# A graph convolution's last target tile of 53 nodes: from a dense product to a sum over fetched rows, in eight of nine hops

## The chip, the cores and the metric

The kernel runs on one core of a Trainium2 chip. The metric is the device time of one execution in microseconds (us), as the median of several runs.

## The reference

Three graph convolutions, each with three hops over the same graph, then a residual and a layer norm. There are 3,125 nodes with 256 features and 50,000 edges, sorted by target.

```python
def _tagconv(x, src, dst, norm, W, b):
    out = x @ W[0]
    h = x
    for k in range(1, K + 1):          # K = 3
        msg = norm[:, None] * h[src]
        h = jax.ops.segment_sum(msg, dst, num_segments=x.shape[0])
        out = out + h @ W[k]
    return out + b
...
h = jax.nn.relu(_tagconv(x, src, dst, norm, W1, b1))
h = jax.nn.relu(_tagconv(h, src, dst, norm, W2, b2))
x = _layernorm(x + _tagconv(h, src, dst, norm, W3, b3))
```

## The kernel before

Each layer is worked from the inside out: V3 = h W3, then V2 = A V3 + h W2, V1 = A V2 + h W1 and the output A V1 + h W0, so that a hop (L, k) is one sum over the edges plus a projection. The nodes are 25 tiles of 128, the last of 53; V has two float16 halves of 256 columns, a value and its remainder. In every hop the 19 first target tiles are dense: 25 matmuls of a block of the edge-count matrix A8 (fp8) against V, which stays in the chip's memory. Target tiles 19 to 23 are gathered: V is also stored to vh in HBM, GpSimd (POOL) fetches 128 rows at a time by an indirect DMA into one of 24 slots of GB, 18 fetches per tile, and five steps of four matmuls, each into its own 32 of the 128 target rows, add them with the one-hot matrix SG. Tile 24, the last, was dense too, with a float16 matrix AT of 64 columns: 24 pairs of matmuls and one more, values into rows 0 to 63 and remainders into rows 64 to 127. The table STEPS says after which dense tile a gathered tile's steps come; a hop's fetches start when all rows of the hop before are stored, and a fetch into a used slot waits until TensorE has read it.

Of the kernel before, what the change touches and what calls it, by code (L numbers as in the profile page):

```python
# [5 lines left out]
P = 128  # L6
N = 3125
E = 50000
F = 256
NT = 25  # L10
# [8 lines left out]
TD = 19  # L19
ND = TD * P  # L20
DENSE = [*range(TD), NT - 1]
# [19 lines left out]
NR = NE + NTB  # L41
NHOP = 2 * (NT - 1 - TD)
NGA = NHOP * PF
NST = GV * (NT - 1 - TD)
WG = WIN // GRAN
FULL = (GV - 1) * WG
NSLOT, NFIRST = 24, 16
# [16 lines left out]
SPREAD = 17  # L64
RULED = 24
OUTSIDE = 4096.0
LAST = {4: 5, 8: 10, 11: 15, 15: 20, 18: 25}
MEANWHILE = (6, 8, 14)
LATER = (0, 2, 5, 9, 10, 15)
AHEAD = 4  # L70
# [27 lines left out]
    return P if t < NT - 1 else TAIL  # L98


def schedule():

    out = [("T", 0, 0), ("T", 0, 1)]
    for t in range(NT):
        if t + 2 < NT:
            out.append(("T", 0, t + 2))
        out.append(("P", 0, 3, t))
    for L in range(3):
        for k in (2, 1, 0):
            done, at, turned, fresh = [], 0, 0, []  # L110
            steps = FIRST if (L, k) == (0, 2) else LAST if (L, k) == (2, 0) else STEPS
            for i, t in enumerate(DENSE):
                out.append(("P", L, k, t))
                if k == 0 and L < 2:
                    out += [("P", L + 1, 3, c) for c in fresh]
                    fresh = done[turned:]
                    out += [("T", L + 1, c) for c in fresh]
                    turned = len(done)
                done.append(t)
                for s in range(at, steps.get(i, at)):  # L120
                    out.append(("G", L, k, s))
                    if last_step(s):
                        out.append(("P", L, k, tile_of(s)))
                        done.append(tile_of(s))
                        assert s == steps[i] - 1
                at = steps.get(i, at)
        if L < 2:
            out += [("P", L + 1, 3, c) for c in fresh]
            out += [(*what, c) for what in (("T", L + 1), ("P", L + 1, 3)) for c in done[turned:]]
    return out  # L130


def tile_of(s):

    return TD + s // GV


def last_step(s):

    return s % GV == GV - 1  # L140


def window(g, v):

    return g * GV + (v if g % PG == 0 else (v + 1) % GV)


def fetches(s):

    v, g = s % GV, P // GH * (s // GV)  # L150
    d = PF * (g // PG) + P // GH * v
    if v < GV - 1:
        return [(d + j, window(g + j, v)) for j in range(P // GH)]
    return [(d + j, window(g + PG * j, v)) for j in range(P // (GH * PG))]


def multiplied(s):

    v, g = s % GV, P // GH * (s // GV)
    share = PG if last_step(s) else 1  # L160
    d = PF * (g // PG) + P // GH * v
    return [(d + j // share, window(g + j, v)) for j in range(P // GH)]


def ring():

    slots, use, before = list(range(NFIRST)), {}, {}
    out = []
    for n in range(9 * NGA):
        if n == NGA:  # L170
            slots = list(range(NFIRST, NSLOT)) + slots
        b = slots.pop(0)
        slots.append(b)
        use[b] = use.get(b, 0) + 1
        out.append((b, use[b], before.get(b)))
        before[b] = n
    return out


# [222 lines left out]
def trailing(sched, empty, split):  # L402

    out = []
    held = None
    waiting = []

    def ends():
        return [("V",) + it[1:] for it in waiting]

    for it in sched:
        if it[0] == "G":
            continue
        if it[0] == "T":
            out.append(it)
            continue
        L, k, t = it[1:]  # L420
        if k == 2 and held:
            out.append(held)
            held = None
        if (L, k) == (0, 2):
            if t in DENSE:
                gs = [("B", gi) for gi in groups_of(DENSE.index(t) + 1)]
                out += gs[:empty] + waiting + gs[empty:split] + ends() + gs[split:] + [("A", DENSE.index(t))]
                waiting = []
            waiting.append(it)
            continue  # L430
        if waiting:
            out += waiting + ends()
            waiting = []
        out.append(it)
        if held:
            out.append(held)
        held = ("V",) + it[1:] if k > 0 else None
        if held and (L, k) != (0, 3):
            out.append(held)
            held = None  # L440
    return out


def bass_tag_gnn_layernorm(nc, x, table, heads, edges, Ws, bs, vd, vh, out):
# [14 lines left out]
                v_no[it[1:]] = len(v_no)  # L459
            n_of[it[1:]] = len([key for key in n_of if key[:2] == it[1:3]])  # L460
    p_of = {e: key for key, e in pe_no.items()}
    step_of = {d: st for st in range(NST) for d, _ in fetches(st)}
    RING = ring()
    HOPS = [(L, k) for L in range(3) for k in (2, 1, 0)]
    for L, k in HOPS:
        for st in range(NST):
            if last_step(st):
                free_of[(L, k, st)] = ("s_ps", pe_no[(L, k, tile_of(st))] + 1)
    order = {(L, k): sorted(range(NT), key=lambda t: pe_no[(L, k, t)]) for L in range(3) for k in range(4)}
# [2 lines left out]
    with ExitStack() as ctx:  # L472
# [82 lines left out]
        bank_of, free, user = {}, [0, 1, 2, 5, 6], {}  # L555
        for e, (L, k, t) in p_of.items():
            few = (L, k) == (0, 2) or (L, k) == (0, 3) and t >= NT - 4
            if (L, k, t) == (0, 2, 0) or k < 3 and t not in DENSE:
                b = 7
            else:  # L560
                b = next(i for i in free if not few or i < 5)
                free.remove(b)
                free.append(b)
            bank_of[e] = b
            before = [f for f in range(e) if bank_of[f] == b]
            if before:
                user[e] = before[-1]
# [119 lines left out]
        def _(pool):  # L687
# [129 lines left out]
            for h, (L, k) in enumerate(HOPS):  # L817
                pool.wait_ge(s_vd[vbuf[(L, k + 1)]], 16 * (NT + 1) * (h // 2 + 1))
                was = None
                for st in range(NST):  # L820
                    for d, p in fetches(st):
                        slot, _, before = RING[NGA * h + d]
                        if before is not None:
                            hop, earlier = divmod(before, NGA)
                            key = (*HOPS[hop], step_of[earlier])
                            if key != was:
                                name, count = free_of[key]
                                pool.wait_ge(S[name], count)
                            was = key
                        pool.indirect_dma_start(GB[:, slot, :], None, vh[vbuf[(L, k + 1)]][:, :],  # L830
                                                bass.IndirectOffsetOnAxis(ap=KS[:, p:p + 1], axis=0))\
                            .then_inc(s_gb[slot], 16)
# [136 lines left out]
        def _(pe):  # L969
# [103 lines left out]

            def gather(L, k, st):

                t, h = tile_of(st), HOPS.index((L, k))
                e = pe_no[(L, k, t)]
                acc = bank[7]
                if st == 0 or last_step(st - 1):
                    emptied(p_of[user[e]])  # L1080
                    project(L, k, t, acc)
                for j, (d, p) in enumerate(multiplied(st)):
                    if h == 0:
                        pe.wait_ge(S["s_s5"], 3 + p // SGW)
                    slot, use, _ = RING[NGA * h + d]
                    pe.wait_ge(s_gb[slot], 16 * use)
                    mm = pe.matmul(acc[GH * j:GH * j + GH, :], SG[:, p, :], GB[:, slot, :], start=False,  # L1087
                                   stop=last_step(st), skip_group_check=True)
                mm.then_inc(S["s_ps" if last_step(st) else "s_gm"], 1)

            def work(it, within={}):
# [19 lines left out]
                    return  # L1111
                _, L, k, t = it
                e = pe_no[(L, k, t)]
                if k < 3 and t not in DENSE:
                    reckon(L, k, t)
                    return
                if (L, k, t) == (0, 3, 0):
# [64 lines left out]
            within, hop_over = {}, False  # L1182
            for it in SCHED:
                k, t = (3, it[2]) if it[0] == "T" else it[2:]
                hop_over = (k, t) == (0, NT - 2) if k < 3 else hop_over
                if k == 3 and it[1] == 0 and t >= AHEAD + 2 * (it[0] == "T"):
                    within.setdefault(t - AHEAD - 2 * (it[0] == "T"), []).append(it)
                elif k == 3 and it[1] > 0 and hop_over:
# [14 lines left out]
        def _(dve):  # L1203
# [106 lines left out]
            def dl_(ins):  # L1310
                nonlocal nd
                nd += 1
                ins.then_inc(S["s_dd"], 1)
                dve.wait_ge(S["s_dd"], nd)
# [65 lines left out]
            def verdict_maxima():  # L1380
# [3 lines left out]
                                      ALU.max))  # L1384
                dl_(dve.tensor_copy(chk[:, 12:15], stat[:, 12 * NT:12 * NT + 3]))
                dl_(dve.tensor_reduce(chk[:, 15:16], dg[:, 0, :], AX.X, ALU.add))
                n = NHOP * PW
                kd, inside = KD[:, 0:n], t1[:, 0, 0:n]
                dl_(dve.tensor_scalar(inside, kd, 0.0, None, ALU.is_ge))
                dl_(dve.scalar_tensor_tensor(t1[:, 0, P:P + n], kd, float(GH), inside, ALU.is_lt, ALU.mult))  # L1390
                dl_(dve.tensor_reduce(chk[:, 32:33], t1[:, 0, P:P + n], AX.X, ALU.add))
                dl_(dve.tensor_reduce(chk[:, 33:34], dg[:, 0, 0:TD], AX.X, ALU.add))
                dl_(dve.tensor_tensor(chk[:, 33:34], chk[:, 33:34], dg[:, 0, NT - 1:NT], ALU.add))
                dl_(dve.tensor_tensor(chk[:, 22:23], chk[:, 32:33], chk[:, 33:34], ALU.add))
                dl_(dve.tensor_reduce(chk[:, 17:18], ast[:, :], AX.X, ALU.max))
                dve.tensor_scalar(chk[:, 16:17], chk[:, 17:18], AMAX, None, ALU.is_ge).then_inc(S["s_ck"], 1)
# [182 lines left out]
```

## Time and profile before

| | |
|---|---|
| time, median of 3 runs | 1787.33 us (1784.09 to 1787.64) |
| the profiled execution: time, span | 1781.26 us, 1779.5 us |
| TensorE (PE) busy, x7597 | 1414.5 us, 79% of the span |
| VectorE (DVE), ScalarE (ACT), GpSimd (POOL) busy | 636.8, 358.8, 816.2 us |
| mean granted TensorE clock | 0.871 of full speed |
| chain that ended last | PE 71%, issue 18%, DVE 5% |
| dense matmuls L1158, x4104 | 1066.6 us busy, 222.2 us of "issue" before them |
| tail matmuls L1136 and L1138, x216 each | 27.3 and 27.4 us busy |
| gather matmuls L1087, x900 | 58.5 us busy |
| indirect fetches L830, x810 | 776.5 us busy; idle before 925.3, of it 532.2 for L1087 |

Busy time is a share of an engine's span; the chain is followed back from the last instruction, and "issue" in it is time in which the engine waited for nothing that the profile shows.

### The profile page before, as it was taken

What the parts mean: (1) busy time and instruction counts of PE and PEld (TensorE: products, weight loads), DVE (VectorE), ACT (ScalarE), POOL (GpSimd) and SP (SyncE); (2) the same over time, 40 slices, a digit from 0 to 9 for tenths busy, and PEclk for the clock granted to TensorE, in tenths of its full rate; (3) what the DMA queues carried; (4) which work ended last, traced back from release to release, by engine and by line L of the source; (5) the groups of instructions that cost most, each with busy time, mean ns of one, the idle gap of its engine ahead of it and who ended that gap; (6) DMA issues with size and microseconds to landing.
All of it is one profiled execution on the core that took longest, in us unless ns stands there. A gap on an engine that the chain in (4) does not pass through costs nothing.

```text
span 1779.5 us, 19821 instructions
## 1 busy us (share of the span) xinstructions
PE 1414.5 (79%) x7597; PEld 650.5 (37%) x7597; DVE 636.8 (36%) x1623; ACT 358.8 (20%) x863; POOL 816.2 (46%) x909
## 2 busy tenths in 40 slices
PE   5888887878777797879787977879678967896677
PEld 4544443334233342324232433334233423342223
DVE  7754432323233343223222323334223322333334
ACT  6654431101011120111110111112011101111112
POOL 7544445463534425544545344542544454444442
PEclk9898988888888898879887988889878988898879
DMA  4322223332222223322333222222322332233332
GB/s 141 117 75 69 69 78 96 95 100 69 79 69 68 77 64 94 90 86 81 101 93 89 70 73 73 83 74 62 97 80 75 92 89 83 79 95 95 104 89 67
DMA packets 86045, 150.42 MB, mean 85 GB/s; under 512 B 18200, under 2 KB 59831, under 8 KB 85944
## 3 DMA queue, kind: packets, MB, share of 16 engines
q0 software_dynamic: 39184, 107.00, 21.3%
q1 hardware_dynamic: 46760, 42.08, 7.3%
q8 instruction: 63, 1.03, 0.2%
q14 instruction: 38, 0.31, 0.1%
HBM read 116.90 MB, written 32.10 MB: 84 GB/s over the span
## 4 chain that ended last, share of the span: by engine, by line
PE 71%; issue 18%; DVE 5%; another core or an unknown queue 4%; ACT 2%; POOL 0%; DMA 0%; DVEq 0%; POOLq 0%
PE pb L1158 53%; PE pb L1068 7%; PE pb L1070 4%; PE pb L1087 3%; PE pb L987 2%; PE pb L1136 1%; PE pb L1163 1%; DVE pb L1500 1%; ACT A L873 1%; DVE gT L1449 1%; DVE V L1471 1%; PE pb L1108 0%; ACT t L953 0%; DVE stat L1364 0%
## 5 line engine op out<-in xcount | busy, mean ns | idle before, releaser
L1158 PE MATMUL pb<-V,A 128*128 128x512 f16 x4104 | 1066.6, 404 | 226.9 <-issue 222.2
L830 POOL DMA_INDIRECT GB<-vh,KS x810 | 776.5, 959 | 925.3 <-PE pb L1087 532.2
L1158 PEld LDWEIGHTS pb<-V,A 128*128 128x128 fp8e4 x4104 | 408.3, 101 | 783.2 <-issue 405.9
L1500 DVE SCALAR_TENSOR_TENSOR pb<-pb,cst,t 128x256 f32<-128x256 f32 (+1 forms) x225 | 110.2, 490 | 680.6 <-ACT t L953 507.4
L953 ACT ACTIVATE t<-pb,cst 128x256 f32<-128x256 f32 (+1 forms) x250 | 118.3, 473 | 866.8 <-remote 610.8
L1068 PE MATMUL pb<-Whl,gT 128*128 128x512 f16 x576 | 221.5, 408 | 35.3 <-issue 24.7
L1070 PE MATMUL pb<-Whl,gT 128*128 128x256 f16 x576 | 165.4, 287 | 33.5 <-issue 33.1
L1471 DVE SCALAR_TENSOR_TENSOR V<-V,pb 128x256 f16<-128x256 f16 (+1 forms) x225 | 94.1, 420 | 94.7 <-ACT V L927 79.5
L927 ACT ACTIVATE V<-pb 128x256 f16<-128x256 f32 (+1 forms) x225 | 85.7, 383 | 129.9 <-DVE pb L1500 118.2
L1068 PEld LDWEIGHTS pb<-Whl,gT 128*128 128x128 f16 x576 | 58.9, 102 | 129.7 <-issue 82.5
L1505 DVE SCALAR_TENSOR_TENSOR w<-bb,cst,t 128x256 f32<-128x256 f32 (+1 forms) x50 | 24.1, 482 | 189.3 <-ACT t L953 136.5
L1364 DVE TENSOR_REDUCE stat<-V 128x1 f32<-128x256 f16 x225 | 91.4, 412 | 0.2
L873 ACT ACTIVATE A<-pb 128x500 fp8e4<-128x500 f32 x122 | 70.3, 588 | 67.5 <-PE pb L987 47.5
L1491 DVE TENSOR_REDUCE ast<-A 128x1 f32<-128x610 uint8 x100 | 77.8, 778 | 0.0
L987 PE MATMUL pb<-GB,Whl 128*128 128x125 f16 x499 | 52.6, 232 | 30.9 <-ACT A L873 21.7
L1070 PEld LDWEIGHTS pb<-Whl,gT 128*128 128x128 f16 x576 | 59.1, 103 | 46.0 <-issue 36.9
L953 ACT ACTIVATE t<-pb 128x256 f32<-128x256 f32 (+1 forms) x50 | 19.2, 384 | 224.3 <-PE pb L1070 75.9
L987 PEld LDWEIGHTS pb<-GB,Whl 128*128 128x128 f16 x499 | 40.0, 104 | 65.2 <-ACT A L873 33.6
L1087 PE MATMUL pb<-GB,SG 128*32 128x512 f16 x900 | 58.5, 385 | 0.0
L1163 PE MATMUL pb<-V,A 128*128 128x256 f16 x171 | 48.9, 286 | 6.2 <-issue 6.2
L1524 DVE SCALAR_TENSOR_TENSOR g<-pb,cst,t 128x256 f32<-128x256 f32 (+1 forms) x25 | 12.1, 482 | 101.4 <-ACT t L953 76.5
L1343 DVE TENSOR_TENSOR Whl<-Whl,GB 128x1024 f16<-128x1024 f16 x63 | 43.3, 687 | 11.9 <-PE pb L987 6.2
(194 smaller groups left out, 608.8 us busy)
## 6 DMA issues: line engine op xcount, KB each, us to landing
vh<-V SPq DMA_DIRECT2D x216, 128.0 KB
GB<-vh,KS POOLq DMA_INDIRECT x810
xr<-in_x SPq DMA_DIRECT2D x24, 128.0 KB
out<-g SPq DMA_DIRECT2D x24, 128.0 KB
xr<-in_W SPq DMA_DIRECT2D x16, 128.0 KB
V<-in_x SPq DMA_DIRECT2D x4, 384.0 KB, 6.5
V<-in_x SPq DMA_DIRECT2D x3, 512.0 KB, 5.1
V<-in_W SPq DMA_DIRECT2D x2, 512.0 KB, 4.6
```

Of the source, the lines that this page charges most:

```text
L830: pool.indirect_dma_start(GB[:, slot, :], None, vh[vbuf[(L, k + 1)]][:, :], bass.IndirectOffsetOnAxis(ap=KS[:, p:p + 1], axis=0))\
L873: act.activation(to.rearrange("p a (g w) -> p a g w", w=GD), BB[gi % 2][:, 0:n * KEYS].rearrange("p (g a w) -> p a g w", a=NT, w=GD), ACT. ...
L927: act.activation(V[vbuf[(L, k)]][0:r, t, 0:F], PB[e][0:r, 0:F], ACT.Copy, scale=1.0 / SC).then_inc(S["s_a2"], 1)
L953: act.activation(t1[0:r, e % RB, :], lo, ACT.Copy, scale=sc).then_inc(S["s_a1"], 1)
L987: mm = pe.matmul(BB[gi % 2][:, k * KEYS:(k + 1) * KEYS], OB[:, b % NO, vis % BV // VL, :, vis % VL], OK[:, b % NO, vis % BV // VL, :, vis ...
L1068: pe.matmul(acc[:, :], gT[:, t, c, 0, :], Whl[:, L % 2, c, k, :], start=(c == 0), stop=False, skip_group_check=True)
L1070: mm = pe.matmul(acc[:, F:512], gT[:, t, c, 1, :], Whl[:, L % 2, c, k, 0:F], start=False, stop=(k == 3 and c == 1), skip_group_check=True)
L1087: mm = pe.matmul(acc[GH * j:GH * j + GH, :], SG[:, p, :], GB[:, slot, :], start=False, stop=last_step(st), skip_group_check=True)
L1158: mm = pe.matmul(acc[:, :], A8[:, a, t * P:(t + 1) * P], src[:, a, :], start=False, stop=(n == NT - 1), skip_group_check=True)
L1364: dve.tensor_reduce(stat[:, col:col + 1], ap, axis, ALU.max, apply_absolute_value=True).then_inc(S["s_st"], 1)
L1471: dve.scalar_tensor_tensor(lo, vb[0:r, t, 0:F], -SC, hi, ALU.mult, ALU.add).then_inc(S["s_v"], 1)
L1500: dve.scalar_tensor_tensor(hi, hi, cst[0:r, 1, t:t + 1], lt, ALU.mult, ALU.add).then_inc(S["s_d1"], 1)
```

## The change

In the eight hops after the first (LONG) tile 24 leaves the dense list and becomes a sixth gathered tile. It has 53 targets, so two groups of 32 targets suffice: nine fetches rather than 18, and five steps of four matmuls, each 256 columns wide; a fetched row's value half goes to target rows 0 to 63 and its remainder half to rows 64 to 127, each in a quarter of 32. It is the first gathered tile of a hop, after dense tile 2, and the gathered tiles 19 to 23 follow after tiles 5, 8, 12, 15 and 18; in the last hop it is the very last work, after dense tile 18 and behind tile 23 after dense tile 17. The first hop stays as it was. The slots of GB are given out in the new order. Left out of the diff below: small edits of bookkeeping (which tiles count as dense when PSUM banks are given out, which tile ends a hop, the check of the edge count).

```diff
--- before.py
+++ after.py
@@ -41,7 +41,8 @@
 NR = NE + NTB
 NHOP = 2 * (NT - 1 - TD)
 NGA = NHOP * PF
-NST = GV * (NT - 1 - TD)
+NST = GV * (NT - TD)
+LONG = ((0, 1), (0, 0), (1, 2), (1, 1), (1, 0), (2, 2), (2, 1), (2, 0))
 WG = WIN // GRAN
 FULL = (GV - 1) * WG
 NSLOT, NFIRST = 24, 16
@@ -64,7 +65,8 @@
 SPREAD = 17
 RULED = 24
 OUTSIDE = 4096.0
-LAST = {4: 5, 8: 10, 11: 15, 15: 20, 18: 25}
+LONGER = {2: 5, 5: 10, 8: 15, 12: 20, 15: 25, 18: 30}
+LAST = {4: 5, 7: 10, 10: 15, 14: 20, 17: 25, 18: 30}
 MEANWHILE = (6, 8, 14)
 LATER = (0, 2, 5, 9, 10, 15)
 AHEAD = 4
@@ -98,6 +100,19 @@
     return P if t < NT - 1 else TAIL
 
 
+def dense(L, k):
+
+    return DENSE[:TD] if (L, k) in LONG else DENSE
+
+
+def sequence(L, k):
+
+    most, last = [*range(NST - GV)], [*range(NST - GV, NST)]
+    if (L, k) == (2, 0):
+        return most + last
+    return last + most if (L, k) in LONG else most
+
+
 def schedule():
 
     out = [("T", 0, 0), ("T", 0, 1)]
@@ -108,8 +123,8 @@
     for L in range(3):
         for k in (2, 1, 0):
             done, at, turned, fresh = [], 0, 0, []
-            steps = FIRST if (L, k) == (0, 2) else LAST if (L, k) == (2, 0) else STEPS
-            for i, t in enumerate(DENSE):
+            steps = FIRST if (L, k) == (0, 2) else LAST if (L, k) == (2, 0) else LONGER if (L, k) in LONG else STEPS
+            for i, t in enumerate(dense(L, k)):
                 out.append(("P", L, k, t))
                 if k == 0 and L < 2:
                     out += [("P", L + 1, 3, c) for c in fresh]
@@ -117,12 +132,11 @@
                     out += [("T", L + 1, c) for c in fresh]
                     turned = len(done)
                 done.append(t)
-                for s in range(at, steps.get(i, at)):
+                for s in sequence(L, k)[at:steps.get(i, at)]:
                     out.append(("G", L, k, s))
                     if last_step(s):
                         out.append(("P", L, k, tile_of(s)))
                         done.append(tile_of(s))
-                        assert s == steps[i] - 1
                 at = steps.get(i, at)
         if L < 2:
             out += [("P", L + 1, 3, c) for c in fresh]
@@ -148,32 +162,42 @@
 def fetches(s):
 
     v, g = s % GV, P // GH * (s // GV)
-    d = PF * (g // PG) + P // GH * v
+    q = P // GH if tile_of(s) < NT - 1 else PG
+    d = PF * (g // PG) + q * v
     if v < GV - 1:
-        return [(d + j, window(g + j, v)) for j in range(P // GH)]
-    return [(d + j, window(g + PG * j, v)) for j in range(P // (GH * PG))]
+        return [(d + j, window(g + j, v)) for j in range(q)]
+    return [(d + j, window(g + PG * j, v)) for j in range(q // PG)]
 
 
 def multiplied(s):
 
     v, g = s % GV, P // GH * (s // GV)
+    q = P // GH if tile_of(s) < NT - 1 else PG
     share = PG if last_step(s) else 1
-    d = PF * (g // PG) + P // GH * v
-    return [(d + j // share, window(g + j, v)) for j in range(P // GH)]
-
-
-def ring():
+    d = PF * (g // PG) + q * v
+    return [(d + j // share, window(g + j, v)) for j in range(q)]
+
+
+def fetched(L, k):
+
+    hops = [(a, b) for a in range(3) for b in (2, 1, 0)]
+    before = hops[:hops.index((L, k))]
+    return NGA * len(before) + PF * sum(hop in LONG for hop in before)
+
+
+def ring(sched):
 
     slots, use, before = list(range(NFIRST)), {}, {}
-    out = []
-    for n in range(9 * NGA):
-        if n == NGA:
+    out = {}
+    for L, k, s in (it[1:] for it in sched if it[0] == "G"):
+        if (L, k) == (0, 1) and len(slots) == NFIRST:
             slots = list(range(NFIRST, NSLOT)) + slots
-        b = slots.pop(0)
-        slots.append(b)
-        use[b] = use.get(b, 0) + 1
-        out.append((b, use[b], before.get(b)))
-        before[b] = n
+        for d, _ in fetches(s):
+            b = slots.pop(0)
+            slots.append(b)
+            use[b] = use.get(b, 0) + 1
+            out[fetched(L, k) + d] = (b, use[b], before.get(b))
+            before[b] = (L, k, s)
     return out
 
 
@@ -422,7 +446,7 @@
             out.append(held)
             held = None
         if (L, k) == (0, 2):
-            if t in DENSE:
+            if t in dense(L, k):
                 gs = [("B", gi) for gi in groups_of(DENSE.index(t) + 1)]
                 out += gs[:empty] + waiting + gs[empty:split] + ends() + gs[split:] + [("A", DENSE.index(t))]
                 waiting = []
@@ -817,16 +840,13 @@
             for h, (L, k) in enumerate(HOPS):
                 pool.wait_ge(s_vd[vbuf[(L, k + 1)]], 16 * (NT + 1) * (h // 2 + 1))
                 was = None
-                for st in range(NST):
+                for st in (it[3] for it in SCHED if it[:3] == ("G", L, k)):
                     for d, p in fetches(st):
-                        slot, _, before = RING[NGA * h + d]
-                        if before is not None:
-                            hop, earlier = divmod(before, NGA)
-                            key = (*HOPS[hop], step_of[earlier])
-                            if key != was:
-                                name, count = free_of[key]
-                                pool.wait_ge(S[name], count)
-                            was = key
+                        slot, _, before = RING[fetched(L, k) + d]
+                        if before not in (None, was):
+                            name, count = free_of[before]
+                            pool.wait_ge(S[name], count)
+                        was = before
                         pool.indirect_dma_start(GB[:, slot, :], None, vh[vbuf[(L, k + 1)]][:, :],
                                                 bass.IndirectOffsetOnAxis(ap=KS[:, p:p + 1], axis=0))\
                             .then_inc(s_gb[slot], 16)
@@ -1073,17 +1093,26 @@
 
             def gather(L, k, st):
 
-                t, h = tile_of(st), HOPS.index((L, k))
+                t = tile_of(st)
                 e = pe_no[(L, k, t)]
                 acc = bank[7]
                 if st == 0 or last_step(st - 1):
                     emptied(p_of[user[e]])
-                    project(L, k, t, acc)
+                    if t == NT - 1:
+                        tail(L, k, acc)
+                    else:
+                        project(L, k, t, acc)
                 for j, (d, p) in enumerate(multiplied(st)):
-                    if h == 0:
+                    if (L, k) == (0, 2):
                         pe.wait_ge(S["s_s5"], 3 + p // SGW)
-                    slot, use, _ = RING[NGA * h + d]
+                    slot, use, _ = RING[fetched(L, k) + d]
                     pe.wait_ge(s_gb[slot], 16 * use)
+                    if t == NT - 1:
+                        for m in range(2):
+                            at = HALF * m + GH * j
+                            mm = pe.matmul(acc[at:at + GH, 0:F], SG[:, p, :], GB[:, slot, F * m:F * (m + 1)],
+                                           start=False, stop=last_step(st), skip_group_check=True)
+                        continue
                     mm = pe.matmul(acc[GH * j:GH * j + GH, :], SG[:, p, :], GB[:, slot, :], start=False,
                                    stop=last_step(st), skip_group_check=True)
                 mm.then_inc(S["s_ps" if last_step(st) else "s_gm"], 1)
@@ -1111,7 +1140,7 @@
                     return
                 _, L, k, t = it
                 e = pe_no[(L, k, t)]
-                if k < 3 and t not in DENSE:
+                if k < 3 and t not in dense(L, k):
                     reckon(L, k, t)
                     return
                 if (L, k, t) == (0, 3, 0):
...
```

## Rows read from the trace of the kernel before

**Rows 1.** Timeline of PE, end of a hop: start, us, engine, instruction.
```profile
645.85 0.30 PE L1056 MATMUL pb<-Whl,gT 128*64 128x256 f16 x1
...
649.03 0.39 PE L1068 MATMUL pb<-Whl,gT 128*128 128x512 f16 x1
...
650.65 1.26 PE L1087 MATMUL pb<-GB,SG 128*32 128x512 f16 x20
```

**Rows 2.** Stretches: us, busy of PE, PEld, DVE, ACT, POOL, PEclk, DMA.
```profile
830.00:1010.00 180.00, 146.78 (x722) 62.02 (x718) 51.10 (x108) 27.12 (x66) 85.57 (x90) 0.86 0.31 90
900.00:905.00 5.00, 2.64 (x5) 0.46 (x6) 0.00 (x0) 0.00 (x0) 2.86 (x4) 0.50 0.38 106
```

**Rows 3.** Timelines of POOL and PE, start of a hop: dense tiles 1 and 2 end.
```profile
836.87 0.95 POOL L830 DMA_INDIRECT GB<-vh,KS  x1 [15.61 <-DMA vh<-V]
...
846.90 0.94 POOL L830 DMA_INDIRECT GB<-vh,KS  x1 [0.30 <-issue]
...
844.23 0.27 PE L1163 MATMUL pb<-V,A 128*128 128x256 f16 x1
...
850.17 0.27 PE L1163 MATMUL pb<-V,A 128*128 128x256 f16 x1
```

More of the change, by code:

```diff
@@ L461, in bass_tag_gnn_layernorm @@
     p_of = {e: key for key, e in pe_no.items()}
-    step_of = {d: st for st in range(NST) for d, _ in fetches(st)}
-    RING = ring()
+    RING = ring(SCHED)
     HOPS = [(L, k) for L in range(3) for k in (2, 1, 0)]
     for L, k in HOPS:
-        for st in range(NST):
+        for st in range(NST if (L, k) in LONG else NST - GV):
             if last_step(st):
@@ L557, in bass_tag_gnn_layernorm @@
             few = (L, k) == (0, 2) or (L, k) == (0, 3) and t >= NT - 4
-            if (L, k, t) == (0, 2, 0) or k < 3 and t not in DENSE:
+            if (L, k, t) == (0, 2, 0) or k < 3 and t not in dense(L, k):
                 b = 7
@@ L819, in _ @@
                 was = None
-                for st in range(NST):
+                for st in (it[3] for it in SCHED if it[:3] == ("G", L, k)):
                     for d, p in fetches(st):
-                        slot, _, before = RING[NGA * h + d]
-                        if before is not None:
-                            hop, earlier = divmod(before, NGA)
-                            key = (*HOPS[hop], step_of[earlier])
-                            if key != was:
-                                name, count = free_of[key]
-                                pool.wait_ge(S[name], count)
-                            was = key
+                        slot, _, before = RING[fetched(L, k) + d]
[3 more added lines that the diff above has]
+                        was = before
                         pool.indirect_dma_start(GB[:, slot, :], None, vh[vbuf[(L, k + 1)]][:, :],
@@ L1184, in _ @@
                 k, t = (3, it[2]) if it[0] == "T" else it[2:]
-                hop_over = (k, t) == (0, NT - 2) if k < 3 else hop_over
+                if it[0] == "P" and k < 3:
+                    hop_over = k == 0 and t == order[(it[1], 0)][-1]
                 if k == 3 and it[1] == 0 and t >= AHEAD + 2 * (it[0] == "T"):
@@ L1386, in verdict_maxima @@
                 dl_(dve.tensor_reduce(chk[:, 15:16], dg[:, 0, :], AX.X, ALU.add))
-                n = NHOP * PW
+                n = NE
                 kd, inside = KD[:, 0:n], t1[:, 0, 0:n]
@@ L1392, in verdict_maxima @@
                 dl_(dve.tensor_reduce(chk[:, 33:34], dg[:, 0, 0:TD], AX.X, ALU.add))
-                dl_(dve.tensor_tensor(chk[:, 33:34], chk[:, 33:34], dg[:, 0, NT - 1:NT], ALU.add))
                 dl_(dve.tensor_tensor(chk[:, 22:23], chk[:, 32:33], chk[:, 33:34], ALU.add))
```

## The prediction

> TensorE bounds the hops, and its clock bounds TensorE. A dense tile takes 850.17 - 844.23 = 5.94 us where nothing holds it up [rows 3], so 19 of them, the last tile and five gathers would make a hop of some 126 us; the hop between 830 and 1010 took about 180, with stretches at a granted clock of 0.50 and PE busy for half of the time [rows 2].
>
> The dense last tile takes 649.03 - 645.85 = 3.18 us [rows 1]. In its place stand its projection, about 0.45 us, and five steps of four matmuls. A step of 512 columns takes 1.26 / 5 = 0.25 us [rows 1]; with 256 columns I estimate 0.13 to 0.16, or 0.7 in all, and 1.2 with the projection. So a hop loses 2.0 us of TensorE. In the last hop I count nothing: its work on dense tile 18 now stands close before the end. Seven hops give 14 us at full clock. If the slow stretches shrink in proportion to the work (180 / 126), they give 20 us.
>
> Against it stand nine fetches more per hop, at 10.03 / 8 = 1.25 us each. The ninth is issued at 846.90 and the tile is wanted near 851, so it just arrives [rows 3]; the 27th would be issued near 869.5, and the sixth dense tile ends near 870 at full clock, later with a slow stretch. In hops that open a layer I expect waits of about 2 us, partly given back by the clock. The likeliest sum is -16 us.
>
> It ends slower if these two waits cost 3 us in every hop on top of a sixth burst of gather matmuls that brings the clock down earlier: 8 x 3 us against the 14 gained gives about 1797 us.
>
> I predict 1771 us, with a range of 1753 to 1788; the chance of faster is 0.79, of no change 0.07, of slower 0.14.

## The result and the profile after

Ten runs of the changed kernel have a median of 1811.94 us (1798.46 to 1819.76), ten of the kernel before beside it 1783.3 us. The ratio is 1.0155, with a 95% interval of 1.0126 to 1.0185: the kernel became slower. The profiled execution spans 1808.4 us, at a mean granted clock of 0.864.

From the page of the kernel after, the head and three of the costliest groups (line, engine, tiles, count | busy us, mean ns | idle us before, releaser):

```profile
span 1808.4 us, 19428 instructions
...
PE 1408.1 (78%) x7365; PEld 637.8 (35%) x7365; DVE 637.0 (35%) x1622; ACT 358.9 (20%) x863; POOL 885.2 (49%) x981
...
L850 POOL DMA_INDIRECT GB<-vh,KS x882 | 846.2, 959 | 893.1 <-PE pb L1116 476.2
L1187 PE MATMUL pb<-V,A 128*128 128x512 f16 x4104 | 1051.4, 402 | 178.0 <-issue 174.2
...
L1113 PE MATMUL pb<-GB,SG 128*32 128x256 f16 x160 | 28.1, 318 | 76.1 <-issue 75.1
```

TensorE has less to do (1408.1 us where it had 1414.5) and yet the span is 29 us longer. The new line L1113, the tail's gather matmuls, stands out: 28.1 us busy and 76.1 us of idle time before them, 104 us for 160 matmuls. By the timeline that is 19 to 21 us in each of five hops, 2.4 and 2.8 us in the two hops that open a layer and 0.73 us in the last. Of the idle time the table of waits gives 1.0 us to a fetch and 75.1 us to "issue", which is no wait that the profile shows.

The timeline of PE after dense tile 2 of a hop, what answers to [rows 1]; in brackets the idle time before:

```profile
860.32 0.27 PE L1192 MATMUL pb<-V,A 128*128 128x256 f16 x1
860.52 0.30 PE L1076 MATMUL pb<-Whl,gT 128*64 128x256 f16 x1
...
861.08 0.35 PE L1113 MATMUL pb<-GB,SG 128*32 128x256 f16 x3
861.86 0.27 PE L1113 MATMUL pb<-GB,SG 128*32 128x256 f16 x1 [0.43 <-issue]
863.25 0.27 PE L1113 MATMUL pb<-GB,SG 128*32 128x256 f16 x1 [1.13 <-issue]
...
877.37 0.37 PE L1113 MATMUL pb<-GB,SG 128*32 128x256 f16 x1 [1.72 <-issue]
...
880.87 0.41 PE L1113 MATMUL pb<-GB,SG 128*32 128x256 f16 x3 [0.31 <-issue]
881.21 0.61 PE L1088 MATMUL pb<-Whl,gT 128*128 128x512 f16 x1
```

From its projection to the next tile's the tail takes 881.21 - 860.52 = 20.7 us here, where the dense tail took 3.18 us [rows 1]. Its matmuls pass one at a time, about one in 1 us.

What answers to [rows 2] (busy of PE, PEld, DVE, ACT, POOL; PEclk, DMA share, GB/s):

```profile
830.00:1010.00 180.00, 143.75 (x697) 61.08 (x696) 51.21 (x108) 26.74 (x66) 93.91 (x99) 0.87 0.33 96
861.00:882.00 21.00, 6.05 (x25) 2.01 (x24) 0.49 (x1) 0.49 (x2) 12.79 (x14) 0.63 0.30 87
```

What answers to [rows 3], the timeline of POOL at this hop's start: the first fetch, the ninth, the 24th, and the first after a pause.

```profile
847.00 0.94 POOL L850 DMA_INDIRECT GB<-vh,KS  x1 [12.28 <-DMA vh<-V]
...
857.01 0.95 POOL L850 DMA_INDIRECT GB<-vh,KS  x1 [0.30 <-issue]
...
875.80 0.94 POOL L850 DMA_INDIRECT GB<-vh,KS  x1 [0.30 <-issue]
881.30 0.95 POOL L850 DMA_INDIRECT GB<-vh,KS  x1 [4.55 <-PE pb L1113]
```

The fetches arrived as forecast: the ninth was issued at 857.01 and the tail began at 861.08. But read beside the timeline of PE these lines tell something else. Call a slow stretch the time from the first gap of more than 0.2 us on PE until the last such gap is over and the granted clock is back at full speed. Here it opens at 861.4, 14.4 us after the run of 24 fetches began, and ends at 883.5, 6.8 us after it ended (876.74). In the kernel before, the hop of [rows 3] began its run of 24 at 836.87 and had its slow stretch from 852.2 to 874.4, on dense tile 3. Every run of 18 or 24 fetches from the second hop on in both traces has a slow stretch that opens 11.6 to 16.8 us after the run began; with one exception (a run of 24 behind which eight more fetches follow after only 3 us) it closes 5 to 9 us after the run ended. The change's separate runs of nine have none of their own.

### The profile page after: what moved, and what is told of

It reads as the page before. It is cut to its first block, busy times and chain, and to the rows that moved or that the text cites. A ratio compares the mean times of both kernels' runs of the same rounds, so it can differ in the third digit from the quotient of the medians.

```text
span 1808.4 us, 19428 instructions
## 1 busy us (share of the span) xinstructions
PE 1408.1 (78%) x7365; PEld 637.8 (35%) x7365; DVE 637.0 (35%) x1622; ACT 358.9 (20%) x863; POOL 885.2 (49%) x981
## 4 chain that ended last, share of the span: by engine, by line
PE 68%; issue 18%; another core or an unknown queue 5%; DVE 4%; ACT 2%; POOL 1%; DMA 0%; DVEq 0%; POOLq 0%; ACTq 0%
PE pb L1187 50%; PE pb L1088 7%; PE pb L1090 4%; PE pb L1116 3%; PE pb L1007 2%; PE pb L1113 1%; PE pb L1192 1%; DVE pb L1529 1%; DVE gT L1478 1%; ACT A L893 1%; DVE V L1500 1%; ACT t L973 1%; PE pb L1137 0%; POOL GB L850 0%
## 5 line engine op out<-in xcount | busy, mean ns | idle before, releaser
L850 POOL DMA_INDIRECT GB<-vh,KS x882 | 846.2, 959 | 893.1 <-PE pb L1116 476.2
L1187 PE MATMUL pb<-V,A 128*128 128x512 f16 x4104 | 1051.4, 402 | 178.0 <-issue 174.2
L1113 PE MATMUL pb<-GB,SG 128*32 128x256 f16 x160 | 28.1, 318 | 76.1 <-issue 75.1
```

Source lines behind the costliest of these rows:

```text
L1187: mm = pe.matmul(acc[:, :], A8[:, a, t * P:(t + 1) * P], src[:, a, :], start=False, stop=(n == NT - 1), skip_group_check=True)
```

## The experiments

The kernel before took 1783.3 us beside the change, 1737.07 us beside the first three experiments and 1779.05 us beside the other four. Ratios are to the kernel before in the same group of runs. There is one trace of the kernel before, that beside the change; where an experiment's trace is set beside it, the two come from different groups.

**The tail after dense tile 4 instead of 2**

```diff
-LONGER = {2: 5, 5: 10, 8: 15, 12: 20, 15: 25, 18: 30}
+LONGER = {4: 5, 5: 10, 8: 15, 12: 20, 15: 25, 18: 30}
```

Expected: 

> The changed kernel with one number moved: in its seven hops with the early tail, the tail's five steps come after dense tile 4 instead of dense tile 2; the fetches, their order, and all matmuls stay. Theory (the slow stretch of TensorE that opens some 18 us into a hop lets through about twenty matmuls in 20 us whatever their size, so twenty small gather matmuls there use up the room of twenty dense ones): the stretch falls on dense tile 3 again, the tail's twenty matmuls take about 0.7 us in at least five of the seven hops instead of 19 to 20 us, and the time comes out below that of before, near 1770 us (ratio 0.99). Rival (nine more fetches per hop and their traffic, or one more burst of gather matmuls per hop that brings a slow stretch of its own): the time stays near that of the change, 1800 us or more (ratio 1.01 or above).

Measured: 1781.42 us, ratio 1.0233 [1.0177, 1.0289]. The tail itself now runs at full speed, as the group of its matmuls and the timeline of PE show:

```profile
L1113 PE MATMUL pb<-GB,SG 128*32 128x256 f16 x160 | 5.8, 275 | 0.0
```

```profile
874.83 0.73 PE L1113 MATMUL pb<-GB,SG 128*32 128x256 f16 x20
```

Yet the kernel is no faster, so the place of the tail in a slow stretch is not the cause by itself. In the hop of that line the nine slots that the tail frees and the 18 of the next gathered tile are filled in one run of 27 fetches, from 875.41 to 909.3 on POOL's timeline, and the slow stretch after it goes from 887.9 to 916.8: 28.9 us, where it took 16.8 us in the trace of before. In the six other hops with the early tail the nine and the 18 are two runs with a pause of 2.0 to 2.4 us, and there the run of nine has a slow stretch too, of 2 to 7.5 us. The theory fell in this form; the slow time moved with the fetches.

**A dense tile in twice as many matmuls, tile 3 or tile 5**

```diff
+                        if a < NT - 1 and t == 3 and (L, k) != (0, 2):      # or t == 5
+                            for m in range(2):
+                                mm = pe.matmul(acc[:, F * m:F * (m + 1)], A8[:, a, t * P:(t + 1) * P],
+                                               src[:, a, F * m:F * (m + 1)], start=False,
+                                               stop=(n == NT - 1), skip_group_check=True)
+                            continue
                         if a < NT - 1:
```

Expected of tile 3: 

> The kernel before, with dense tile 3 of the eight later hops worked in 48 matmuls of 256 columns instead of 24 of 512: the same products and sums, twice the instructions. Tile 3 is the one on which the slow stretch falls in six of the eight hops. Theory (a slow stretch counts instructions, not columns): of some twenty matmuls that pass in a stretch each carries half the work, so about 10 x 0.216 = 2.2 us more are left over per hop, 13 us in six hops: ratio about 1.007. Rival (it counts columns or work): no change, ratio 1.000, as with tile 5 split.

Expected of tile 5: 

> The kernel before, with dense tile 5 of the eight later hops split in the same way. In the trace of before tile 5 runs at the full clock in nearly all hops. Both theories: 48 matmuls at about 0.108 us instead of 24 at 0.216 us, ratio about 1.000, within 0.003; if the split itself costs time by its added weight loads, it shows here and is taken off the split of tile 3.

Measured: tile 3 split 1756.69 us, ratio 1.0116 [1.0081, 1.0152]; tile 5 split 1772.72 us, ratio 1.0201 [1.0135, 1.0267]. The first came out in the direction of the theory but half again as large, 19.6 us where 13 were expected. The second missed: the split costs 35.7 us there although the 384 half matmuls themselves hardly wait (43.4 us busy, 0.8 us idle before). What became of it stands one tile later. Two windows tell it, each from the start of a fetch run to the first gap that PE's timeline marks, in the kernel before and with tile 5 split (us, PE busy and its matmuls, PEclk, DMA share, GB/s):

```profile
881.29:895.15 13.86, 13.86 (x77) 1.00 0.46 135
```

```profile
877.04:886.83 9.79, 9.65 (x79) 1.00 0.52 144
```

TensorE comes to its first gap after 77 and 79 matmuls (counting those under way when the run begins), not after the same time: 13.86 us when most of them are 512 columns wide, 9.79 us when 48 of them are halves. In the eight hops of the split kernel it is 53 to 75 matmuls started in 6.2 to 11.0 us before the first gap of over 0.2 us; for the same fetch run with tile 3 split instead, in the same group of runs, 67 to 80 in 13.4 to 16.8 us, and for the runs of 18 in the trace of before, 61 to 76 in 12.6 to 15.4 us. So what runs out during a fetch run is counted in matmuls rather than in time. If each added matmul costs the time of a dense one, tile 5 split should cost 8 x 24 x 0.216 = 41 us, measured 35.7; the same sum for tile 3 is twice the 19.6 us measured there, which is not explained.

**Few fetches**: the kernel before, with 2 of 18 fetches per gathered tile in the last seven hops.

```diff
+    last = [d for s in range(NST) if last_step(s) for d, _ in fetches(s)]
...
-        use[b] = use.get(b, 0) + 1
+        use[b] = use.get(b, 0) + (n < 2 * NGA or n % NGA in last)
...
+                        if h > 1 and not last_step(st):
+                            continue
                         pool.indirect_dma_start(GB[:, slot, :], None, vh[vbuf[(L, k + 1)]][:, :],
...
-                    pe.wait_ge(s_gb[slot], 16 * use)
+                    if h < 2 or last_step(st):
+                        pe.wait_ge(s_gb[slot], 16 * use)
```

Expected: 

> The kernel before with 16 of each gathered tile's 18 fetches left out in the last seven hops; all matmuls stay and sum rows that earlier fetches left. Theory C (the slow stretches are opened by the runs of fetches): they vanish from the last seven hops, which fall from some 180 us to about 130, and the time falls by 250 to 350 us, ratio 0.80 to 0.86. Rival (bursts of gather matmuls, or the dense work itself, open them): stretches of the same length some 14 us after each burst, ratio 0.98 to 1.00.

Measured, in one run: 1377.45 us, 0.774 of the kernel before. Two windows of its trace, the fifth and the sixth hop, each from the end of dense tile 18 to the next one's (columns as in [rows 2]), and the group of the gather matmuls:

```profile
709.16:835.03 125.87, 125.87 (x727) 60.57 (x726) 51.51 (x108) 27.12 (x66) 9.47 (x10) 1.00 0.15 45
835.03:978.49 143.46, 143.46 (x850) 72.96 (x848) 69.61 (x180) 33.30 (x89) 9.47 (x10) 1.00 0.10 31
```

```profile
L1091 PE MATMUL pb<-GB,SG 128*32 128x512 f16 x900 | 58.2, 381 | 0.4 <-DMA GB<-vh,KS 0.4
```

With all 900 gather matmuls and all dense ones in place, PE is busy for the whole of both hops at full clock, and all seven hops have a granted clock of 1.00. The runs of fetches open the slow stretches; bursts of gather matmuls do not. With the fetches their traffic goes too (45 GB/s in the fifth hop, where [rows 2] have 90), and TensorE's waits for them, so the run does not tell which part of a fetch does it.

**The change again, with few tail matmuls, and without the tail's fetches**

```diff
                         for m in range(2):                                  # few tail matmuls
                             at = HALF * m + GH * j
+                            if (j, m) != (1, 1):
+                                continue
```

```diff
-            use[b] = use.get(b, 0) + 1                                      # no tail fetches
+            use[b] = use.get(b, 0) + (tile_of(s) < NT - 1 or (L, k) == (0, 1))
...
+                        if tile_of(st) == NT - 1 and (L, k) != (0, 1):
+                            continue
                         pool.indirect_dma_start(GB[:, slot, :], None, vh[vbuf[(L, k + 1)]][:, :],
...
-                    pe.wait_ge(s_gb[slot], 16 * use)
+                    if t < NT - 1 or (L, k) == (0, 1):
+                        pe.wait_ge(s_gb[slot], 16 * use)
```

Expected of the change again: 

> The changed kernel itself, as the level for the next two on the same chip: ratio near 1.0155 to the kernel before.

Expected of few tail matmuls: 

> The changed kernel with 15 of the tail's 20 gather matmuls left out in each of the eight later hops (one per step stays); all fetches stay. Theory A (in five of the hops the tail's matmuls stand in the first slow stretch, which lets some twenty matmuls through whatever their size, so each keeps out a dense one of 0.216 us): 15 x 0.216 = 3.2 us less in each of five hops and about 0.5 us in the others, 16 to 18 us, a ratio 0.009 to 0.010 below that of the change itself. Theory B (the loss is that of the nine more fetches): no more than the matmuls' own time at full speed, 15 x 0.035 us x 8 = 4 us, 0.002 below the change itself.

Expected of no tail fetches: 

> The changed kernel with the tail's nine fetches left out in the last seven hops; its matmuls stay and sum rows that an earlier fetch left. Theory B (slow stretches follow the fetch runs, so the nine fetches lengthen those of the hops that open a layer and of the last hop): about 12 us in the two openers and 8 us in the last hop come back, a ratio 0.010 or more below that of the change itself, and the last hop's fetch run before the end is 12 long again, not 18. Theory A: within 0.003 of the change itself.

Measured: the change again 1814.72 us, ratio 1.0179 [1.0117, 1.0241]; with 15 of the 20 tail matmuls left out 1795.81 us, 1.01 [1.0062, 1.0137]; without the tail's fetches 1732.39 us, 0.9752 [0.97, 0.9805]. So the 15 matmuls cost 18.9 us, in sum about what theory A had, and the fetches 82.3 us, four times what theory B had. Both theories hold a part. The group of the tail's matmuls, in the change again and with 15 left out:

```profile
L1113 PE MATMUL pb<-GB,SG 128*32 128x256 f16 x160 | 27.9, 319 | 74.0 <-issue 73.0 <-DMA GB<-vh,KS 1.0
```

```profile
L1115 PE MATMUL pb<-GB,SG 128*32 128x256 f16 x40 | 9.7, 297 | 17.8 <-issue 15.4 <-DMA GB<-vh,KS 2.0
```

Why theory B was too low is seen on POOL's timeline without the tail's fetches, at the start of the fifth hop:

```profile
823.02 0.94 POOL L852 DMA_INDIRECT GB<-vh,KS  x1 [13.63 <-issue]
...
840.68 0.95 POOL L852 DMA_INDIRECT GB<-vh,KS  x1 [0.30 <-issue]
844.75 0.94 POOL L852 DMA_INDIRECT GB<-vh,KS  x1 [3.13 <-PE pb L1116]
```

Nine of the 24 slots are taken by the tail and need no fetch, so the first run is 15 long, not 24, then comes a pause and a run of nine. The slow stretch shrinks from 22 to 12 us (836.2 to 848.1). So this kernel is better than the one before not only by the tail's shorter matmuls; its first run is shorter too. It issues 819 fetches, the kernel before 810, and it is 46.7 us faster.

The hops, from the end of dense tile 18 to the next hop's, in us, worked out from the starts of each dense tile's 25th matmul in the traces; "end" is what follows tile 18 of the last hop. Hops 4 and 7 open a layer.

```
hop                         2      3      4      5      6      7      8      9    end
before                  189.9  204.9  182.3  180.5  205.7  183.9  178.7  189.1   14.5
after                   194.1  206.9  194.0  180.2  209.6  186.8  180.6  197.9   12.7
the change again        194.5  207.3  193.1  180.8  206.7  193.3  180.6  197.9   12.4
15 tail matmuls less    194.2  206.9  190.7  177.6  205.6  183.7  177.6  197.5   12.3
no tail fetches         196.8  197.9  173.9  170.7  197.6  174.8  170.3  190.6   12.6
few fetches (before)    186.9  143.5  130.8  125.9  143.5  130.8  125.9  126.2   14.3
```

From before to after, hops 2, 3, 5, 6 and 8 together lose 11.7 us, the two that open a layer 14.6 us, the last hop 8.8 us; the end gains 1.8 us and the untouched first hop 4.5 us. Each row is one trace: in the two traces of the changed kernel the seventh hop differs by 6.5 us and no other by more than 2.9 us.

## Why the prediction was wrong

The prediction was a gain of 16 us, to 1771 us; measured were 1811.94 us, 1.55% slower than before.

The main cause: some 60 to 80 matmuls into a run of indirect fetches issued one behind the other, TensorE falls to about one matmul in 1 to 2 us, with no wait that the profile shows, until mostly 5 to 9 us after the run has ended. This is called a slow stretch here. The change adds nine fetches to each of eight hops, and in five of them it puts the tail's twenty narrow matmuls into the slow stretch of the hop's first run. On one chip the kernel before took 1779.05 us and the changed kernel 1814.72 us. Without the tail's nine fetches in seven hops the changed kernel took 1732.39 us, 82.3 us less, and would have been faster than before; with 15 of the tail's 20 matmuls left out instead it took 1795.81 us, 18.9 us less. With 16 of 18 fetches of each gathered tile left out of the kernel before, and every matmul in place, its last seven hops ran at full clock and the time fell from 1779.05 to 1377.45 us.

**The slow stretches were taken for a property of the work.** The prediction let them shrink in proportion to TensorE's work ("180 / 126", 20 us instead of 14). This is the step that failed first. They follow the fetches: in the fifth hop of the changed kernel a run of 24 fetches from 847.00 to 876.74 has its slow stretch from 861.4 to 883.5. With most fetches gone from the kernel before this hop takes 125.87 us with PE busy throughout, where it had taken 180.5 us. So the 126 us that the prediction had for such a hop at full speed were right, and the 55 us above them went with the 80 of its 90 fetches that were left out.

**The nine fetches were priced as arrivals.** The prediction asked only whether they land in time, and gave them about 2 us of waiting in two hops. They did land in time: 1.0 us of waits for fetches before the tail's 160 matmuls in all. Their price lies elsewhere: leaving them out gave back 1814.72 - 1732.39 = 82.3 us for 63 fetches, 1.31 us each, about the 1.25 us that GpSimd needs to issue one. This is the cost within the new order, where leaving the nine out also makes a hop's first run 15 long instead of 24; it is no price for fetches in general, as the 560 left out of the kernel before gave back 401.6 us, 0.72 us each. Against the kernel before, the runs grew where the trace shows the loss: in the first hop of the second layer the tail's nine freed slots were refilled after a pause of only 3 us, and a slow stretch of 21 us became one of 41 (that hop took 11.7 us longer); in the last hop the fifth run has 18 fetches instead of 12, and its slow stretch takes 16 us instead of 8 (8.8 us longer). The five hops with the tail in the slow stretch lost 11.7 us together. These are differences of one trace each.

**The new tail was sized by its columns.** The prediction gave it 1.2 us, from steps of 0.13 to 0.16 us. At full speed that is right, and even a little high: moved behind dense tile 4 the twenty matmuls took 0.73 us, with 0.11 us from the start of one step to the next. Where the change puts them they stand in the slow stretch of the hop's first run in five hops, and took 104 us in eight hops: 19 to 21 us in each of five, 6 us in the other three together. The slow stretch of a hop's first run let 16 to 23 matmuls start in the kernel before, most of them 512 columns wide, and 22 to 28 in those five hops. So twenty narrow ones keep out nearly twenty dense ones of 0.216 us, some 4 us, more than the 3.18 us that the dense tail took. That one had run at full clock in the hops looked at, before the next run of fetches began. The 15 matmuls left out in eight hops gave back 18.9 us; 15 x 0.216 us in each of the five hops where they stand squarely in the stretch are 16 us. The sum fits, but the hops do not all: from the first trace of the change to the one without them the hops 4 to 8 became 2.6 to 4.0 us shorter each, while hops 2 and 3, where the tail stands in the stretch too, gained nothing. Why is open.

**The rival named was near in its size and wrong in its mechanism.** It had 1797 us by late fetches and a burst of gather matmuls that brings the clock down. All 900 gather matmuls remain in the kernel of 1377.45 us, at full clock. Nor is the tail's place alone to blame: moved to where it runs at full speed, the kernel was still 1.0233 times as long as before. The tail's refill then comes close before the next run: in one hop it joins it, 27 fetches in a row with a slow stretch of 29 us, and in six it has a slow stretch of its own, of 2 to 7.5 us.

**The clock follows, it does not lead.** In the slow stretch the gaps come first:

```profile
861.00:864.00 3.00, 0.99 (x8) 1.00 0.40 112
864.00:867.00 3.00, 0.74 (x3) 0.91 0.36 107
867.00:870.00 3.00, 0.91 (x3) 0.50 0.34 96
```

These are three windows of PE alone at the start of that slow stretch in the trace after (us, busy and matmuls, granted clock, DMA share, GB/s). In the first, PE is busy for 0.99 of 3 us at the clock of 2.4 GHz; only then does the granted clock go to its level of 1.2 GHz, and it is back at full speed at 883.5 us, after the fetch run is over (876.74) and matmuls come densely again. The Trainium skill, "TensorE: Matmul & The Clock Gate", section "Part 1: The HAM clock gate", has the array's clock fall to 1.2 GHz when the array has idled and rise to 2.4 GHz when it is kept busy; the trace agrees with that order. By that rule the low clock is a consequence of the gaps, and a kernel without them keeps 2.4 GHz, as the hops with few fetches did (granted clock 1.00).

What stays open is how a run of fetches holds back TensorE's instructions: by GpSimd's writing of descriptors, by the traffic itself or by something that both share. This was not tried. Late blocks of instructions hardly explain it: in the trace of before, the 16 KB packets of the instruction queue next to the slow stretch from 852.2 to 874.4 us start at 846.7 and 888.1 us and take 0.9 us each, and in 37 of the 40 slow stretches from the second hop on no such packet starts between the first gap and the last.

## What to carry to other kernels

Where one engine issues long runs of indirect fetches beside a TensorE-bound stage, look at POOL's and PE's timelines together before pricing a change: if gaps without a releaser begin some time after a run begins and stop after it ends, a fetch has a price even when it lands early. Here it was 0.72 us over 560 fetches left out of the kernel before and 1.31 us over the tail's 63. Count matmuls as well as columns there: a product moved into such a stretch costs by its instructions, so few wide matmuls are worth more than many narrow ones. Short runs well apart can cost less than the same fetches in one run: 24 in a row had a slow stretch of 22 us, 15 and nine parted by a pause of 3 us one of 12 us. But eight that followed 3 us behind a run of 24 lengthened its slow stretch to 41 us.

## What the runs showed of the hardware

- A fetch run slows TensorE after a count of matmuls rather than after a time: the first gap came after 77 matmuls in 13.86 us, and after 79 in 9.79 us where 48 of them were half as wide. The Trainium skill, "TensorE: Matmul & The Clock Gate", section "Architectural detail: the array is 16× 32×32, not 1× 128×128", gives TensorE a queue 64 deep. The counts of matmuls started between a run's beginning and the first gap lie around that, 53 to 75 and 61 to 76; that it is this queue which is drained is not shown.
- A run of 24 fetches (29.8 us) had slow stretches of mostly 19 to 23 us, a run of 18 (22.3 us) of 13 to 18 us, a run of 12 (14.7 us) of 2 to 10 us; a run of nine (11 us) standing apart had none in the changed kernel, and 2 to 7.5 us with the next run 2 us behind it.
- Four gather matmuls of 128x32, each into its own 32 rows, start almost together, and the next four follow 0.11 us later with 256 columns (five steps from 874.83 to 875.28 us) and 0.22 us later with 512 (from 650.65 to 651.52 us): half the columns, half the time. The merged spans, 0.73 and 1.26 us for twenty, also hold the time in which the last matmul runs out, so a fifth of them is too long for a step.
